# First net of a four-layer block on one core: weights' rounding, first inputs, folding and chunk norms placed elsewhere

## The diff under test

It does four things.

- The three weight matrices are rounded by VectorE in three operations each (`wb`), where GpSimd did it in four.
- The quantisation of the net's first two input groups (`qx`, `xa`, `xb`, groups 0 and 1) is laid beside the queries of the last batch as a third stream. GpSimd's rounding becomes four separate steps `xb`. To make that possible, `xk` and `kT` are moved to where the net's input buffers lie, and `qx` waits for their last readers.
- The folded weights are made in four steps `fold` inside the net, at tiles 6, 8, 10 and 12. `phase1` keeps only waits, and they are for the last residual add instead of the last chunk norm.
- Within the queries the norm of the chunk before (`ap0`) stands after the first `num` instead of ahead of `nq`.

```diff
 def queries_order(b, chunks, way):
-        yield [("fq", C)] + ([("ap0", stats)] if stats is not None else []) + [("nq", C), ("res", C)]
+        yield [("fq", C), ("nq", C), ("res", C)]
         for ht in range(2):
             for g in range(2):
                 yield [("pq", C, ht, g)]
-            yield [("num", C, ht)]
+            yield [("num", C, ht)] + ([("ap0", stats)] if stats is not None and ht == 0 else [])
 def weights_order():
-        for i in range(4):
+        for i in range(3):
+            yield [("wb", m, i)]
             yield []
-            yield [("wb", m, i)]
-        yield from [[]] * 2
+def inputs_order(G):
+    for step in (("qx", G), ("xa", G), ("xb", G, 0), ("xb", G, 1), ("xb", G, 2), ("xb", G, 3)):
+        yield [step]
+        yield []
 # make_plan
-    together(plan, queries_order(3, (0, 2), 0), queries_order(3, (1, 3), 1))
+    together(plan, queries_order(3, (0, 2), 0), queries_order(3, (1, 3), 1), chain(inputs_order(0), inputs_order(1)))
-    plan += [("qx", 0), ("xa", 0), ("qx", 1), ("xa", 1)]
-            plan.append(("xa", T // 4 + 2))
+            plan += [("xa", T // 4 + 2)] + [("xb", T // 4 + 2, i) for i in range(4)]
+        if T in (6, 8, 10, 12):
+            plan.append(("fold", T // 2 - 3))
 # TensorE
         def wt(m, a):
-            w.wait_ge(pool_wq, 4 * (m + 1))
+            w.wait_ge(dve_wr, 3 * (m + 1))
         def phase1():
-            w.wait_ge(dve_norm, CH)
+            w.wait_ge(dve_o, 32)
             w.wait_ge(act_wt, 18)
+        def fold(i):
             w.wait_ge(ld_l1, 64)
...
 # VectorE
+        def wb(m, i):
+            w.wait_ge(act_wq, m + 1)
+            w.wait_ge(dve_wr, 3 * m + i)
+            if i == 0:
+                d = eng.scalar_tensor_tensor(out=wxn, in0=wc, scalar=LEAST, in1=wxn, op0=ALU.max, op1=ALU.add)
+            elif i == 1:
+                d = eng.scalar_tensor_tensor(out=wxn, in0=wc, scalar=LEAST, in1=wxn, op0=ALU.max, op1=ALU.subtract)
+            else:
+                d = eng.tensor_tensor(blk(wxn), blk(wxn), wide(wsc, 96, 16), ALU.mult)
+            d.then_inc(dve_wr, 1)
         def qx(G):
-            if G > 1:
+            if G < 2:
+                w.wait_ge(pe_v, 32)
+                w.wait_ge(pe_phi, 64)
+                w.wait_ge(pool_k2, 32)
+            else:
 # GpSimd
-        def wb(m, i):
...
-        def phase1():
-            w.wait_ge(pe_o, 32)
-            w.wait_ge(dve_norm, CH)
-        def xa(G):
-            w.wait_ge(act_xa, G + 1)
-            rounded(xq[G % 2], xc, xs[G % 2][0], pool_qx, 4 * G)
+        def xb(G, i):
+            x = xq[G % 2]
+            w.wait_ge(act_xa, G + 1)
+            w.wait_ge(pool_qx, 4 * G + i)
...
 # SyncE
         def phase1():
             w.wait_ge(pe_o, 32)
-            w.wait_ge(dve_norm, CH)
```

More of the change, by code:

```diff
@@ L472, in program @@
     top[0] = mark0
+    xk = [take(f"xk{i}", [P, 2, 512]) for i in range(2)]
+    kT = [take(f"kT{i}", [P, 2, 512]) for i in range(2)]
+    keys_end = top[0]
     WT = {n: take(f"W{n}T", [P, 2, 256]) for n in "qkvo"}
@@ L482, in program @@
     kvD = [take(f"kvD{i}", [P, 8, 32]) for i in range(2)]
-    xk = [take(f"xk{i}", [P, 2, 512]) for i in range(2)]
     xq_ = [take(f"xq_{i}", [P, 2, 512]) for i in range(2)]
-    kT = [take(f"kT{i}", [P, 2, 512]) for i in range(2)]
     k2 = [take(f"k2{i}", [P, 2, 512]) for i in range(2)]
@@ L512, in program @@
     xs = [[take(f"fs{i}_{k}", [P, 64]) for k in range(2)] for i in range(2)]
+    assert top[0] <= keys_end
     xqT = [take(f"xqT{i}", [P, 2, P]) for i in range(2)]
@@ L658, in program @@
         "dve_den", "dve_vst", "pool_ones", "dve_tri", "dve_route", "dve_r1", "dve_rM", "dve_slots", "dve_mix"))
-    (pool_setup, pool_res, pool_k2, pool_phi, pool_q, pool_pq, pool_eps, pool_eps1, pool_rstd, pool_shift, pool_wq, pool_qx,
+    (pool_setup, pool_res, pool_k2, pool_phi, pool_q, pool_pq, pool_eps, pool_eps1, pool_rstd, pool_shift, dve_wr, pool_qx,
      pool_ps, pool_R2, pool_at) = (sem(n) for n in (
         "pool_setup", "pool_res", "pool_k2", "pool_phi", "pool_q", "pool_pq", "pool_eps",
-        "pool_eps1", "pool_rstd", "pool_shift", "pool_wq", "pool_qx", "pool_ps", "pool_R2", "pool_at"))
+        "pool_eps1", "pool_rstd", "pool_shift", "dve_wr", "pool_qx", "pool_ps", "pool_R2", "pool_at"))
     (ld_ident, ld_k, ld_v, ld_n, ld_orf, ld_q, ld_o, ld_selq, ld_w, ld_l1, ld_l2, ld_xc, ld_eb, ld_route, ld_rows, ld_at, ld_pk, ld_den) = (
@@ L884, in phase1 @@
         def phase1():
-            w.wait_ge(dve_norm, CH)
+            w.wait_ge(dve_o, 32)
             w.wait_ge(act_wt, 18)
+        def fold(i):
             w.wait_ge(ld_l1, 64)
-            for k in range(2):
-                for o in range(2):
[L891 to L907, removed]
-                for k in range(2):
-                    d = mm(bank(6)[:, 8 * o:8 * o + 8], wo1d[:, k, o * P:(o + 1) * P], wrc[:, k, :], k == 0, k == 1)
+            if i == 0:
+                for k in range(2):
+                    for o in range(2):
+                        d = mm(bank(6)[:, 256 * k + P * o:256 * k + P * o + P], wq1[:, o, k * P:(k + 1) * P], rot[:, o, :])
+            elif i == 1:
+                w.wait_ge(act_fold, 1)
+                for o in range(2):
+                    d = mm(bank(6)[0:64, P * o:P * o + P], wkb[:, o, :], rot[:, o, :])
+            elif i == 2:
+                w.wait_ge(ld_l2, 64)
+                w.wait_ge(dve_vst, 4)
+                w.wait_ge(act_fold, 2)
+                for k in range(2):
+                    d = mm(bank(6)[:, 0:8], lat[:, 0:P], wr8[:, k, :], k == 0, k == 1)
+            else:
+                w.wait_ge(dve_vst, 5)
+                for o in range(2):
+                    for k in range(2):
+                        d = mm(bank(6)[:, 8 * o:8 * o + 8], wo1d[:, k, o * P:(o + 1) * P], wrc[:, k, :], k == 0, k == 1)
             d.then_inc(pe_fold, 1)
@@ L1112, in tensor_program @@
         stages = {"k": k, "v": v, "kn": kn, "phi": phi_, "kv": kv, "kvt": kvt, "wt": wt, "q": q, "nq": nq_, "pq": pq, "num": num,
-                  "o": o, "phase1": phase1, "tt": tt, "up": up, "dn": dn, "phase2": phase2, "pt": pt, "pa": pa, "px": px,
+                  "o": o, "phase1": phase1, "fold": fold, "tt": tt, "up": up, "dn": dn, "phase2": phase2, "pt": pt, "pa": pa, "px": px,
                   "pp": pp, "pv": pv, "M": M_, "R1": R1, "S": S, "V": V, "fo": fo,
@@ L1154, in wa @@
             w.wait_ge(dve_wq, Q * (m + 1))
-            w.wait_ge(pool_wq, 4 * m)
+            w.wait_ge(dve_wr, 3 * m)
             magnitude(wc, wxn).then_inc(act_wq, 1)
@@ L1202, in pq, with fold @@
             eng.activation(flat(way_of(C)["phq"][ht][:, 2 * g:2 * g + 2, :]), bank(b5, 2), ACT.Exp, bias=0.0, scale=1.0).then_inc(act_pq, 1)
-        def phase1():
-            w.wait_ge(pe_o, 32)
-            w.wait_ge(dve_norm, CH)
[L1207 to L1212, removed]
+        def fold(i):
+            w.wait_ge(pe_fold, i + 1)
+            if i == 0:
+                copy(flat(wqR), bank(6)).then_inc(act_fold, 1)
+            elif i == 1:
+                copy(wkR[0:64, :], bank(6)[0:64, 0:256]).then_inc(act_fold, 1)
+            elif i == 3:
+                copy(wo1[:, :, 256:264], bank(6)[:, 0:16].rearrange("p (a b) -> p a b", a=2)).then_inc(act_fold, 1)
         def tt(T):
@@ L1333, in scalar_program @@
         stages = {"k": k, "kn": kn, "phi": phi_, "kvs": kvs, "wa": wa, "xa": xa, "ha": ha, "wt": wt, "q": q, "nq": nq_, "pq": pq,
-                  "phase1": phase1, "tt": tt,
+                  "fold": fold, "tt": tt,
                   "up": up, "ap1": ap1, "phase2b": phase2b, "pt": pt, "pa": pa, "px": px, "pp": pp, "pv": pv, "R1": R1, "S": S,
@@ L1458, in ap0, with fold @@
             norm_apply(X[:, 4 * C:4 * C + 4, :], ("st0", C))
-        def phase1():
-            w.wait_ge(pe_o, 32)
-            w.wait_ge(dve_norm, CH)
-            for v in vst:
-                eng.memset(v, 1.0).then_inc(dve_vst, 1)
-            eng.memset(lat[:, 0:P], 1.0 / D).then_inc(dve_vst, 1)
+        def fold(i):
+            if i == 0:
+                w.wait_ge(pe_o, 32)
+                for v in vst:
+                    eng.memset(v, 1.0).then_inc(dve_vst, 1)
+                eng.memset(lat[:, 0:P], 1.0 / D).then_inc(dve_vst, 1)
+            if i != 2:
+                return
             w.wait_ge(pe_fold, 3)
-            eng.tensor_tensor(wrc, wr8, bank(7)[:, 0:8].unsqueeze(1).to_broadcast([P, 2, 8]), ALU.subtract).then_inc(dve_vst, 1)
+            eng.tensor_tensor(wrc, wr8, bank(6)[:, 0:8].unsqueeze(1).to_broadcast([P, 2, 8]), ALU.subtract).then_inc(dve_vst, 1)
         def qx(G):
@@ L1711, in yn @@
             norm_apply(xr[g][:, 5 * f:5 * f + 5, :], ("yp", g, f), 5)
-        stages = {"setup": setup, "wq": wq, "v": v, "phi": phi_, "kvt": kvt, "nq": nq_, "num": num, "o": o, "st0": st0,
-                  "ap0": ap0, "phase1": phase1, "qx": qx, "up": up, "qa": qa, "qb": qb, "qc": qc, "da": da, "st1": st1,
```

(24 more changed lines are left out.)

## The program it belongs to

```python
# 1: attention with random features, 16 heads of 16, 64 features
q, k, v = split(x @ Wq.T + bq), split(x @ Wk.T + bk), split(x @ Wv.T + bv)
phi(y)  = (exp(y @ orf.T / 16**.25 - sum(y*y)/8) + 1e-6) / 8
kv, ksum = phi(k).T @ v, phi(k).sum(rows)
x = layernorm(x + (phi(q) @ kv / (phi(q) @ ksum)) @ Wo.T + bo)

# 2: the first net; fq rounds blocks of 16 to the FP4 grid (0,.5,1,1.5,2,3,4,6), scale = max|block|/6
h = silu(fq(x) @ fq(w_gate).T) * (fq(x) @ fq(w_up).T)        # 256 -> 704
x = layernorm(x + fq(h) @ fq(w_down).T)

# 3: x = layernorm(x + softmax attention with rotary q and k, 16 heads, low-rank k and v)
# 4: x = layernorm(x + routed experts, 8 experts, top 2, capacity 160 in each of 2 groups)
```

## Where the time went without the edit

| what | value |
|---|---|
| median of 3 runs | 4860.62 us (4857.61 to 4863.25) |
| the profiled execution: its time, its span | 4867.53 us, 4865.7 us |
| TensorE busy | 4533.9 us, 93% |
| VectorE busy | 3525.0 us, 72% |
| ScalarE busy | 2784.9 us, 57% |
| GpSimd busy | 1062.5 us, 22% |
| mean granted TensorE clock | 0.964 |

### Its profile

One profiled execution on the slowest core, in us unless ns is written; L12 is line 12 of the kernel. 1 busy time (PEld: TensorE's weight loads), 2 busy tenths in 40 slices (PEclk: granted clock), 3 DMA queues, 4 the chain that ended last, 5 costly groups with the idle time before them and its releaser, 6 DMA issues. The chain is left out here.

```text
span 4865.7 us, 65499 instructions
## 1 busy us (share of the span) xinstructions
PE 4533.9 (93%) x25453; PEld 1689.2 (35%) x25456; DVE 3525.0 (72%) x3872; ACT 2784.9 (57%) x5253; POOL 1062.5 (22%) x1003
## 2 busy tenths in 40 slices
PE   8888887899997999999999999999999999999895
PEld 4434343566663222222222222222222132222374
DVE  2554445787788777888777888777888988888241
ACT  2222222333331777888777777777777767788511
POOL 2434323344531121000121110112111011000223
PEclk9999999899997999999999999999999999999998
DMA  3000100002121223111324122233222121222233
GB/s 100 24 18 28 57 9 19 5 27 70 57 74 52 90 98 122 54 59 65 93 90 134 57 79 80 72 104 116 73 78 79 57 68 52 77 74 74 95 100 58
DMA packets 233082, 333.23 MB, mean 68 GB/s; under 512 B 37026, under 2 KB 174308, under 8 KB 230724
## 3 DMA queue, kind: packets, MB, share of 16 engines
q1 hardware_dynamic: 229892, 321.19, 20.1%
q0 software_dynamic: 2880, 7.87, 0.9%
HBM read 221.50 MB, written 98.04 MB: 66 GB/s over the span
## 5 line engine op out<-in xcount | busy, mean ns | idle before, releaser
L1526 DVE TENSOR_REDUCE mx<-ps 128x1 f32<-128x1024 f32 x2048 | 2406.8, 1219 | 440.5 <-PE ps L707 437.5
L1295 ACT ACTIVATE Pb<-ps 128x512 f32<-128x512 f32 x4096 | 2201.7, 596 | 504.2 <-PE ps L707 499.1
L707 PE MATMUL ps<-QS,KS 98*128 98x512 bf16 x4096 | 1253.3, 387 | 17.3 <-DMA KS<-kd 5.5
L707 PE MATMUL ps<-Pb,VA 128*32 128x512 f32 x8192 | 1100.7, 610 | 0.1
L707 PE MATMUL ps<-KM,QM 64*128 64x512 bf16 x4096 | 662.1, 391 | 56.7 <-DVE mx L1526 54.7
L707 PEld LDWEIGHTS ps<-QS,KS 98*128 98x128 bf16 x4096 | 261.6, 98 | 1088.3 <-ACT Pb L1295 890.0
L707 PEld LDWEIGHTS ps<-KM,QM 64*128 64x128 bf16 x4096 | 179.4, 93 | 614.6 <-issue 351.1
L1866 POOL CAST mrow<-mres 16x128 bf16<-16x128 f32 x64 | 18.7, 291 | 1350.5 <-ACT mres L1124 1350.5
L707 PEld LDWEIGHTS ps<-Pb,VA 128*32 128x32 f32 x8192 | 161.7, 108 | 400.4 <-issue 399.4
L707 PE MATMUL ps<-wdT,hT 128*128 128x256 f32 (+1 forms) x768 | 195.2, 397 | 20.5 <-DVE X L1511 15.6
L1406 DVE TENSOR_TENSOR phi<-ps,ns 128x1024 f32<-128x1024 f32 x64 | 78.2, 1222 | 163.3 <-PE ps L707 163.1
(11 more groups left out here) (251 smaller groups left out, 4619.0 us busy)
## 6 DMA issues: line engine op xcount, KB each, us to landing
QM<-qd SPq DMA_DIRECT2D x128, 256.0 KB
KM<-kd SPq DMA_DIRECT2D x128, 256.0 KB
qd<-parts SPq DMA_DIRECT2D x96, 256.0 KB, 2.8
kd<-parts SPq DMA_DIRECT2D x96, 256.0 KB, 2.8
QS<-qd SPq DMA_DIRECT2D x64, 384.0 KB
KS<-kd SPq DMA_DIRECT2D x64, 384.0 KB
vdr<-vst SPq DMA_DIRECT2D x64, 256.0 KB, 2.4
den<-rd SPq DMA_DIRECT2D x64, 256.0 KB
```

Of the source, the lines that this page charges most:

```text
L707: return eng.matmul(out, a, b, start=start, stop=stop, skip_group_check=skip)
L1295: eng.activation(Pb[(u - 1) % 9], o, ACT.Exp, bias=0.0, scale=0.25).then_inc(act_A, 1)
L1526: eng.tensor_reduce(mx4[qc % 2][:, 4 * i + q, h:h + 1], o, AX, ALU.max).then_inc(dve_D, 1)
```

## On the chip

New time over old: 0.994, so faster.

| | before | after |
|---|---|---|
| median, 4 runs each | 4859.42 us | 4828.88 us |
| lowest to highest | 4857.61 to 4863.25 | 4826.85 to 4828.97 |
| ratio after/before, 95% interval | | 0.994 (0.9927 to 0.9953) |
| profiled execution: span | 4865.7 us | 4827.1 us |
| TensorE, VectorE, ScalarE, GpSimd busy | 4533.9, 3525.0, 2784.9, 1062.5 us | 4518.8, 3535.6, 2783.8, 1025.5 us |

The medians differ by 30.5 us. The spans of the two profiled executions differ by 38.6 us, and that is not the size of the change.

The account below looks back on a forecast made before the run. TensorE's 31.4 us standstill between attention and net was where the change acts hardest. The terms -29 - 3 + 4 + 6 - 4 - 2 = -28 us gave 4833 us, between 4819 and 4847, with 0.94 for faster by over 0.2%.

Parts of the forecast that it names:

- The net may start 2 us after the last attention matmul, 29 us gained: Between attention and net: the 31.4 us TensorE pause shrinks to an allowed 2 us, giving back about 29 us.
- A pause costs TensorE its clock, 3 us come back: First gate matmuls of the net took 4.62 us, later ones 2.53; without the pause some 3 us return, with the transposes.
- Folding inside the net costs 4 us: In the net, where TensorE is nearly always busy, the folding matmuls moved there cost about 4 us.
- The inputs harm the last queries by 6 us: Last queries: two VectorE scalings and eight GpSimd operations are added where TensorE already waits for both; harm 6 us.
- The weights' move gives 4 us: Attention: GpSimd loses weight operations of up to 4.1 us each ahead of `phq`; VectorE's are fewer and shorter; gain 4 us.
- The norm that no longer stands ahead of `stk`: Attention queries: the norm moved from ahead of VectorE's `stk`, which TensorE waits for, gives 2 us.

## Looking back

### Why the prediction was right, and which of its terms were mis-sized

The main cause: ahead of the first net there was one serial pause of 31.4 us between TensorE's last attention matmul and the net's first transpose (the last norm, loads, folding, then scaling and rounding of the first inputs), and the change shortens it to 1.5 us. The kernel went from 4859.42 to 4828.88 us, ratio 0.994 (0.9927 to 0.9953). With inputs and folding both put back into the pause it took 4853.78 us beside 4854.86 us of the kernel before, ratio 1.0001 (0.9991 to 1.0011). With the two moved out and the looser waits for the loads, but the weights' rounding and the norms as before, the ratio was 0.9953 (0.9939 to 0.9966).

The prediction of 4833 us, 4819 to 4847, held: 4828.88 us. Idle time below is TensorE's in the attention, from 60 us to its last matmul; two profiles of the same steps differed in it by 1.7 us. The terms one by one:

- **The net may start 2 us after the last attention matmul, 29 us gained.** Right: the pause became 1.5 us, 29.9 us shorter. The prediction treated this as one move. It is at least two that add up, since VectorE works in order and the folding's subtraction stood ahead of the inputs' scaling. With the inputs alone put back the pause was 20.6 us, with the folding alone 12.8 us, over the 1.5 us left 19.1 and 11.3 us more. That these sum to about the 29.9 us is in part luck: the first holds 6 us of the last norm, and in the second the loads did not wait for that norm. With both put back and the loads waiting for the norm as before, they were issued 6.3 us after the last matmul, and the pause was 31.7 us.
- **A pause costs TensorE its clock, 3 us come back.** Mis-sized: from the start of the first transposes to the start of the first up matmuls it was 6.4 us before and 5.2 us after, so 1.2 us came back. The first gate matmuls still took 4.23 us, at a granted clock of 0.58, although TensorE had stood still for only 1.5 us ahead of the transposes.
- **Folding inside the net costs 4 us.** Mis-sized: its matmuls took 1.05, 0.65, 0.51 and 0.95 us there, 3.2 us in all, but with the inputs early the net took 651.8 us with the folding in it and 653.8 us without. With the inputs late it was 654.4 us with it and 653.1 us without. A cost of 4 us was not seen in either pair. TensorE is 95% busy in the net, and the other 5% is 34 to 38 us of waits. That the folding hides in them is likely but not shown.
- **The inputs harm the last queries by 6 us.** About right: the idle time is 115.6 us with them there and 110.2 us without (5.4 us). With the folding put back as well it is 111.9 us (3.7 us). With the weights on GpSimd and the norms early it is 120.5 us with the inputs there and 114.4 us, in the kernel before, without (6.1 us).
- **The weights' move gives 4 us, since GpSimd's long operations stand ahead of the query features `phq` that TensorE waits for.** The size fits only in part and the reason does not: put back alone, the weights on GpSimd gave 1.9 us more idle time, and with the norms early 5.6 us (120.5 against 114.9 us). The wait for `phq` stayed the same, 26.6 us with the weights on GpSimd and 26.4 us without. The wait for GpSimd's `q`, the squares of the queries, fell, from 11.8 to 9.1 us. GpSimd was rid of 41.3 us, but VectorE took on 16.5 us, and TensorE waits for both. The adding and subtracting operations over the same 1536 columns took 3.44 us on GpSimd and 1.75 us on VectorE. The Trainium skill, page "GPSIMD Engine Reference", section "Engine selection", says that GpSimd is about half as fast for elementwise work with two inputs; the trace agrees, with a factor of 1.97. The multiplication by the block scales took 2.81 us on GpSimd and 1.99 us on VectorE, a factor of only 1.41.
- **The norm that no longer stands ahead of `stk`, the bf16 halves that VectorE makes for TensorE, gives 2 us.** Not so in the changed kernel: with the norms put back early its idle time was 114.9 us, against 115.6 us with them late. With the weights on GpSimd it was 120.5 us with early norms and 117.5 us with late ones, and the wait for `stk` 19.9 and 15.9 us. So this gain and that of the weights overlap. Together they are worth 4.9 us, where 6 us were forecast.

The errors partly cancelled. The pause gave 0.9 us more than the 29 us forecast, the clock 1.8 us less, and the folding cost nothing that can be seen instead of 4 us. Inputs, weights and norms together were put at nothing, and the idle time in the attention grew by 1.2 us. That makes -29.9 - 1.2 + 0 + 1.2 = -29.9 us, beside -30.5 us measured. The interval of the measured ratio is about 6 us to either side, so the close match says little.

What stays open: put back alone, the inputs brought the kernel to 0.9985 and the folding to 0.9984 of the time before. With the weights or the norms put back alone, on the same chip, it was at 0.9958 and 0.9953. Between the medians that is 17 to 20 us for the inputs and 13 to 16 us for the folding, where their pauses explain about 14 us (19.1 less the 5.4 us that late inputs save in the attention) and 11 us. Each interval is 5 to 7 us to either side, and the executions of one kernel spread over as much as 20.5 us on that chip, so whether something beyond the pause is lost there can't be told from these runs.

### What to carry to other kernels

At the seam of two stages, list everything that stands between the last matmul of one and the first of the next, and read in which engine's order the pieces are tied: pieces that look independent add up when one in-order engine has them in a row. Give the next stage's first inputs to engines with idle time in the stage before, even at a price (here 5 us of extra waits for 19 us), and put work that nobody needs yet, like folded weights, into the next stage. Work taken from an engine in a busy stage is worth only the part of it that somebody waited for: 41 us off GpSimd gave 2 to 6 us. Which of the two it was hung on another part of the change, so parts that act on the same waits should be put back together as well as one at a time.

### What the runs showed of the hardware

- TensorE's granted clock does not repeat over the same matmuls from one kernel's profile to another's. Behind the same wait of 1.49 us the first eight gate matmuls took 4.23 us in the changed kernel (granted clock 0.58) and 2.53 us, all at the full 2.4 GHz, in the one with the weights on GpSimd. The last 24 output matmuls ahead of the wait took 5.45 us in the changed kernel and 7.13 us in the other. With the norms put back early both were slow, 7.13 and 4.17 us. What sets this is not shown. The rows with the weights on GpSimd:

```profile
832.79 7.13 PE L718 MATMUL ps<-WoT,aT 128*128 128x256 f32 x24 [2.19 <-DVE aT L1457]
841.42 0.44 PE L721 MATMUL ps<-identity,fq 128*128 128x128 f32 x2 [1.49 <-DVE X L1464]
...
842.56 2.53 PE L718 MATMUL ps<-wgT,xqT 128*128 128x352 f32 x8
```

- In the long pause the clock fell: between 831.1 and 862.8 us of the kernel with both put back it was granted at 0.56 on average, against 0.94 ahead of it, and the folding matmuls there ran at half speed (2.05 us where the same eight took 1.05 us in the net). The Trainium skill, page "TensorE: Matmul & The Clock Gate", section "What's actually happening", puts this down to a monitor that gates the clock by how busy the engine has been; the row of the long pause agrees:

```profile
831.10:862.80 31.70, 6.05 (x25) 5.21 (x24) 14.33 (x38) 2.21 (x4) 12.04 (x8) 0.56 0.12 38
```

- The unchanged third layer, from the end of the net to the last score matmul, took 3047.0 us in the profile with both put back and 3061.2 us in that of the kernel before. A change of half a per cent must be read from the stretch that it touches, and from medians, not from two spans.
